# Attention with a gated FFN: halves of normalised x turned by DMA transposes instead of TensorE

**Profiler page.** The page is one execution under the profiler, slowest core; times in us unless marked ns, Lnnn a source line. Parts: engine busy times, 40 slices in busy tenths (PEclk is TensorE's granted clock), DMA queues, the critical chain, the costliest instruction groups (busy, mean ns, idle before and its releaser), DMA issues.

```text
span 397.3 us, 5070 instructions
## 1 busy us (share of the span) xinstructions
PE 382.7 (96%) x2028; PEld 194.5 (49%) x2028; DVE 225.5 (57%) x427; ACT 151.7 (38%) x254; POOL 85.7 (22%) x79
## 2 busy tenths in 40 slices
PE   9969997799999999999999999999999999999995
PEld 9624453354544446454544445454454446454444
DVE  4523638467845437578674435668765343665545
ACT  2365684663402333642222332553121333545101
POOL 0022231122201341222200332232200333223200
PEclk9998999999999999999999999999999999999999
DMA  8846344510122000000113000000011000000011
GB/s 260 271 136 220 108 128 165 156 42 2 53 81 79 1 2 0 2 0 0 54 53 107 2 0 2 1 2 0 0 54 53 2 1 2 0 0 2 0 53 54
DMA packets 14727, 21.31 MB, mean 54 GB/s; under 512 B 1392, under 2 KB 9328, under 8 KB 14704
## 3 DMA queue, kind: packets, MB, share of 16 engines
q1 hardware_dynamic: 14272, 20.98, 16.1%
q10 hardware_dynamic: 432, 0.02, 0.1%
HBM read 16.79 MB, written 4.19 MB: 53 GB/s over the span
## 4 chain that ended last, share of the span: by engine, by line
PE 85%; ACT 9%; DVE 5%; issue 1%; POOL 0%; ACTq 0%; DVEq 0%; POOLq 0%
PE psum L776 40%; PE psum L869 24%; PE psum L876 3%; PE psum L814 2%; DVE hidden L634 2%; PE psum L834 2%; DVE gate_act L629 2%; ACT gate_act L410 1%; PE psum L755 1%; PE psum L794 1%; PE psum L793 1%; PE psum L798 1%; ACT hid_hi L413 1%; ACT down_w L342 1%; ACT up_w L342 1%; PE psum L844 1%
## 5 line engine op out<-in xcount | busy, mean ns | idle before, releaser
L310 POOL TENSOR_TENSOR hid_lo<-hidden,hid_hi 128x512 f16<-128x512 f32 x56 | 65.6, 1171 | 256.3 <-ACT hid_hi L413 256.3
L629 DVE SCALAR_TENSOR_TENSOR gate_act<-gate_act,psum 128x512 f32<-128x512 f32 x56 | 38.5, 688 | 87.5 <-ACT gate_act L410 86.8
L869 PE MATMUL psum<-down_w,hid_hi 128*128 128x512 f16 (+1 forms) x238 | 85.8, 367 | 0.0
L869 PE MATMUL psum<-down_w,hid_lo 128*128 128x512 f16 (+1 forms) x238 | 85.7, 366 | 0.0
L413 ACT ACTIVATE hid_hi<-hidden 128x512 f16<-128x512 f32 x56 | 35.4, 632 | 88.8 <-DVE hidden L634 88.8
L776 PE MATMUL psum<-xn_hi,gate_w 128*128 128x512 f16 x224 | 58.0, 379 | 5.8 <-ACT up_w L342 5.2
L776 PE MATMUL psum<-xn_hi,up_w 128*128 128x512 f16 x224 | 58.4, 384 | 0.0
L776 PE MATMUL psum<-xn_lo,gate_w 128*128 128x512 f16 x224 | 58.3, 382 | 0.0
L776 PE MATMUL psum<-xn_lo,up_w 128*128 128x512 f16 x224 | 57.8, 381 | 0.0
L410 ACT ACTIVATE gate_act<-psum,tanh_scale 128x512 f32<-128x512 f32 x56 | 38.5, 687 | 48.6 <-PE psum L776 48.6
L418 ACT ACTIVATE probs<-probs 128x512 f32<-128x512 f32 (+1 forms) x17 | 10.3, 607 | 91.2 <-DVE probs L644 91.2
(11 more groups left out here) (121 smaller groups left out, 417.2 us busy)
## 6 DMA issues: line engine op xcount, KB each, us to landing
x_sb<-in_x SPq DMA_DIRECT2D x16, 256.0 KB, 2.9
out<-out_sb SPq DMA_DIRECT2D x15, 256.0 KB, 2.0
w_stage<-in_gate_t SPq DMA_DIRECT2D x7, 512.0 KB, 4.1
w_stage<-in_up_t SPq DMA_DIRECT2D x7, 512.0 KB, 5.3
w_stage<-in_down_t SPq DMA_DIRECT2D x8, 448.0 KB, 4.1
wqkv_sb<-in_wqkv SPq DMA_DIRECT2D x2, 384.0 KB, 7.5
wo_sb<-in_wo SPq DMA_DIRECT2D x1, 256.0 KB, 8.3
bo_row<-in_bo SPq DMA_DIRECT2D x1, 256.0 KB, 5.7
```

The lines of the kernel that those rows point to most:

```text
L310: nc.gpsimd.tensor_tensor(hid_lo[:, c, :], hidden[:, c % 2, :], hid_hi[:, c, :], ALU.subtract).then_inc(lo_made, 1)
L629: nc.vector.scalar_tensor_tensor(out=gate_act[:, c % 2, :], in0=gate_act[:, c % 2, :], scalar=1.0, in1=gate_bank(c), op0=ALU.add, op1=ALU. ...
L869: last = nc.tensor.matmul(down_bank(n, lo, hi), half[:, c, bass.ts(t, P)], down_w[:, c, lo:hi], start=(c == 0 and half is hid_hi), stop=(c ...
```

**Old kernel.**

| what | before |
|---|---|
| median of the runs | 398.88 us |
| the profiled execution: time, span in the trace | 399.16 us, 397.3 us |
| TensorE (PE) busy | 382.7 us, 96% of the span |
| VectorE (DVE), ScalarE (ACT), GpSimd (POOL) busy | 225.5, 151.7, 85.7 us |
| mean granted TensorE clock, of full speed | 0.995 |
| chain that ended last | PE 85%, ACT 9%, DVE 5% |
| DMA | 21.31 MB, 54 GB/s on average |

**Reference program.**

```python
xn = layernorm(x)                              # x: (4, 512, 512)
q, k, v = split(xn @ Wqkv + bqkv)              # each (4, 512, 128)
s = softmax(q @ k.T / sqrt(128)) @ v @ Wo + bo
hidden = silu(xn @ gate_w.T) * (xn @ up_w.T)   # (2048, 1792)
g = silu(hidden @ down_w.T)
out = x + s * g
```

**Modification.** For the batches 1 to 3, xn is first split as it lies, with its rows on the partitions: ScalarE casts `xn_rows_hi` in slots 12 and 13, and GpSimd subtracts `xn_rows_lo` after slot 13. Eight DMA transposes per batch, issued on SP's queue ahead of the output stores of the batch, write the turned halves into `xn_hi` and `xn_lo`. TensorE's transposes and the splits out of PSUM are gone for these batches. The small steps of the next batch's layernorm move from slot 12 and the end of slot 13 to slots 8 and 10, and the normalising itself to slots 12 and 13, two tiles each. Batch 0 is as before.

```diff
     SCORE_SLOTS = {7: (0, 1), 8: (2, 3)}
     NORMALIZE_SLOTS = {9: (0, 1), 10: (2, 3)}
     PT_SLOT, PV_SLOT = 11, 13
+    VARIANCE_SLOT, NEWTON_SLOT = 8, 10
+    APPLY_SLOTS = {12: (0, 1), 13: (2, 3)}
     def pieces(b):
...
         x_sb = sb("x_sb", [P, 2, TT, H], F32)
         xn = sb("xn", [P, TT, H], F32)
+        xn_rows_hi = sb("xn_rows_hi", [P, TT, H], F16)
+        xn_rows_lo = sb("xn_rows_lo", [P, TT, H], F16)
         xn_hi = sb("xn_hi", [P, 2, HC, S], F16)
         xn_lo = sb("xn_lo", [P, 2, HC, S], F16)
         stats = sb("stats", [P, TT, 6], F32)
...
             for g in range(4, len(GROUPS)):
                 load_weights(g)
+            def turn_xn(b):
+
+                for rows, turned, made, sent in ((xn_rows_hi, xn_hi, rows_hi_made, xhi_turned),
+                                                 (xn_rows_lo, xn_lo, rows_lo_made, xlo_turned)):
+                    for t in range(TT):
+                        sp.wait_ge(made, (b - 1) * TT + (t + 1))
+                        sp.dma_start_transpose(turned[:, b % 2, :, bass.ts(t, P)], rows[:, t, :]).then_inc(sent, 16)
+
             for b in range(B):
+                if b + 1 < B:
+                    turn_xn(b + 1)
                 for n, (t, lo, hi) in enumerate(pieces(b)):
                     sp.wait_ge(out_made, pieces_before(b) + n + 1)
                     sp.dma_start(out_tiles[b, t][:, lo:hi], out_sb[:, t, lo:hi]).then_inc(out_stored[t], 16)
...
                 nc.gpsimd.tensor_tensor(hid_lo[:, c, :], hidden[:, c % 2, :], hid_hi[:, c, :],
                                         ALU.subtract).then_inc(lo_made, 1)
+            def take_rows_lo(b):
+                if b > 1:
+                    pool.wait_ge(xlo_turned, (b - 1) * TT * 16)
+                for t in range(TT):
+                    pool.wait_ge(rows_hi_made, (b - 1) * TT + (t + 1))
+                    nc.gpsimd.tensor_tensor(xn_rows_lo[:, t, :], xn[:, t, :], xn_rows_hi[:, t, :],
+                                            ALU.subtract).then_inc(rows_lo_made, 1)
+
             for b in range(B):
                 for c in range(FC):
                     take_hidden_lo(b, c)
...
                         take_qk_lo(b, 0)
                     if c == K_SLOT:
                         take_qk_lo(b, 1)
+                if b + 1 < B:
+                    take_rows_lo(b + 1)
                 if b == 0:
                     pool.wait_ge(rows_loaded, 32)
                 add_bo(b)
         @block.scalar
         def _(act):
-            def take_xn_hi(b, bank):
+            def take_first_xn_hi():
                 for j in range(HC):
-                    act.wait_ge(xt_full, b * HC + (j + 1))
-                    nc.scalar.activation(xn_hi[:, b % 2, j, :], bank(j), ACT.Copy).then_inc(xhi_made, 1)
+                    act.wait_ge(xt_full, j + 1)
+                    nc.scalar.activation(xn_hi[:, 0, j, :], first_xt_bank(j), ACT.Copy).then_inc(xhi_made, 1)
+
+            def take_rows_hi(b, t):
+                if b > 1:
+                    act.wait_ge(xhi_turned, (b - 1) * TT * 16)
+                act.wait_ge(xn_made, b * TT + (t + 1))
+                nc.scalar.activation(xn_rows_hi[:, t, :], xn[:, t, :], ACT.Copy).then_inc(rows_hi_made, 1)
             def cast_weights(g):
                 kind, k = GROUPS[g]
...
             nc.scalar.activation(junk_h[:], gu_scale[:], ACT.Square,
                                  accum_out=square_parts[:, 2:3]).then_inc(gu_square_made, 1)
             cast_weights(0)
-            take_xn_hi(0, first_xt_bank)
+            take_first_xn_hi()
             act.wait_ge(scales_made, 2)
             for b in range(B):
...
                         take_pt_hi(b)
                     if c == PV_SLOT:
                         evacuate_o(b)
+                    if c in APPLY_SLOTS and b + 1 < B:
+                        for t in APPLY_SLOTS[c]:
+                            take_rows_hi(b + 1, t)
                 tanh_y(b, 0)
                 evacuate_attn(b)
                 tanh_y(b, 1)
-                if b + 1 < B:
-                    take_xn_hi(b + 1, next_xt_bank)
                 for n in range(2, len(pieces(b))):
                     tanh_y(b, n)
...
                     nc.vector.scalar_tensor_tensor(out=new, in0=rs_u[:, k, :], scalar=1.5, in1=old,
                                                    op0=ALU.add, op1=ALU.mult).then_inc(ln_step, 1)
-            def layernorm_apply(b):
+            def layernorm_apply(b, tiles):
                 dve.wait_ge(ln_step, (b + 1) * LN_STEPS)
-                if b:
-                    dve.wait_ge(xt_full, b * HC)
-                for t in range(TT):
+                if b == 1:
+                    dve.wait_ge(xt_full, HC)
+                if b > 1:
+                    dve.wait_ge(rows_lo_made, (b - 1) * TT)
+                for t in tiles:
                     nc.vector.tensor_scalar(xn[:, t, :], x_sb[:, b % 2, t, :], mean[:, t:t + 1], rstd[:, t:t + 1],
                                             ALU.subtract, ALU.mult).then_inc(xn_made, 1)
-            def take_xn_lo(b, bank):
+            def take_first_xn_lo():
                 for j in range(HC):
-                    dve.wait_ge(xhi_made, b * HC + (j + 1))
-                    nc.vector.tensor_tensor(xn_lo[:, b % 2, j, :], bank(j), xn_hi[:, b % 2, j, :],
+                    dve.wait_ge(xhi_made, j + 1)
+                    nc.vector.tensor_tensor(xn_lo[:, 0, j, :], first_xt_bank(j), xn_hi[:, 0, j, :],
                                             ALU.subtract).then_inc(xlo_made, 1)
             def scale_gate_up():
...
             nc.vector.tensor_tensor(gu_scale[:], gate_s_sb[:], up_s_sb[:], ALU.mult).then_inc(gu_scale_made, 1)
             layernorm_variance(0)
             layernorm_newton(0)
-            layernorm_apply(0)
+            layernorm_apply(0, range(TT))
             scale_gate_up()
-            take_xn_lo(0, first_xt_bank)
+            take_first_xn_lo()
             for b in range(B):
                 for c in range(FC):
...
                         normalize(b, u)
                     if c == PT_SLOT:
                         take_pt_lo(b)
-                    if c == PT_SLOT + 1 and b + 1 < B:
+                    if c == VARIANCE_SLOT and b + 1 < B:
                         layernorm_variance(b + 1)
+                    if c == NEWTON_SLOT and b + 1 < B:
+                        layernorm_newton(b + 1)
                     if c == PV_SLOT:
                         split_o(b)
-                if b + 1 < B:
-                    layernorm_newton(b + 1)
-                    layernorm_apply(b + 1)
+                    if c in APPLY_SLOTS and b + 1 < B:
+                        layernorm_apply(b + 1, APPLY_SLOTS[c])
                 if b == 0:
                     dve.wait_ge(rows_made, 1)
                 take_half_y(b, 0)
...
                 finish_tile(b, 0)
                 take_half_y(b, 1)
                 finish_tile(b, 1)
-                if b + 1 < B:
-                    take_xn_lo(b + 1, next_xt_bank)
                 for n in range(2, len(pieces(b))):
                     take_half_y(b, n)
                     finish_tile(b, n)
...
                         if t == TT - 1:
                             last.then_inc(xt_full, 1)
-            def transpose_next_xn(b):
-
-                pe.wait_ge(hidden_made, b * FC)
-                pe.wait_ge(xn_made, (b + 1) * TT)
-                for j in range(HC):
-                    if j >= 2:
-                        pe.wait_ge(attn_read, (b - 1) * HT + (j - 1))
-                    for t in range(TT):
-                        last = nc.tensor.transpose(next_xt_bank(j)[:, bass.ts(t, P)], xn[:, t, bass.ts(j, P)],
-                                                   identity[:])
-                    last.then_inc(xt_full, 1)
-
             def gate_chunk(b, c):
                 n = b % 2
                 if b == 0:
...
                 if c == 0 and b:
                     pe.wait_ge(attn_done, b * HT)
+                if c == 1 and b:
+
+                    pe.wait_ge(hidden_made, b * FC)
                 if b == 0 and c == 1:
                     pe.wait_ge(gu_norm_step, 1)
                 for bank, w in ((gate_bank(c), gate_w), (up_bank(c), up_w)):
                     if c >= 2:
                         pe.wait_ge(gact_made if w is gate_w else hidden_made, b * FC + (c - 1))
-                    for half, made in ((xn_hi, xhi_made), (xn_lo, xlo_made)):
+                    for half, made, turned in ((xn_hi, xhi_made, xhi_turned), (xn_lo, xlo_made, xlo_turned)):
+                        if b and c == 0 and w is gate_w:
+                            pe.wait_ge(turned, b * TT * 16)
                         for j in range(HC):
-                            if c == 0 and w is gate_w:
-                                pe.wait_ge(made, b * HC + (j + 1))
+                            if b == 0 and c == 0 and w is gate_w:
+                                pe.wait_ge(made, j + 1)
```

(7 more changed lines are left out.)

**Effect.** The edit saved 1.1% of the run time.

The changed kernel takes 394.41 us (median of four runs, 393.58 to 394.79) against 398.64 us before (four runs, one more than the three behind the 398.88 us above): a ratio of 0.9892 with a 95% interval of 0.9879 to 0.9904, a gain of 4.2 us by the medians and of 3.8 to 4.8 us by the interval.

The account below looks back on a forecast made before the run. The prediction took TensorE to bound the stretch where the change acts. From 398.88 us it took 3 x 1.75 = 5.25 us of transposes and added 0.2 us for extra work, giving 393.8 us, range 393.0 to 398.0 us.

Parts of the forecast that it names:

- The gain: TensorE at the batch ends: sixteen transposes of 1.75 us leave the path three times, at most 5.25 us gained.
- The layernorm moved to earlier slots: Next batch's layernorm steps on VectorE: no gain counted, since only the transposes change on TensorE.
- The DMA transposes: SP's queue: eight in a row at 2.9 us, begun at 93.5 us, end at 116.7 us.
- That margin: End of batch 0: DMA transposes done 3 us before batch 1 needs them at 119.74 us.
- The feared case: SP's queue: transposes of 4 us each end 5.8 us late, three times, 411 us; chance of slower by over 0.2%: 0.17.
- The charge for the work added: Slots 8 to 13: a few us more work on VectorE and ScalarE, charged at 0.2 us in all.
- The second bank: Slots 8 to 13: TensorE has another bank to go on with, so the added work is charged only 0.2 us.

**Why the prediction was right, and the term that was mis-sized.**

The prediction was 393.8 us, with a range of 393.0 to 398.0; the kernel took 394.41 us. The mechanism and the size of the gain were right, and one small charge was too low.

**The gain.** The prediction took the three groups of sixteen TensorE transposes, 1.75 us each, as the whole gain, since TensorE was busy without a gap around them. That is the main cause of the 4.2 us measured. With everything that turns xn left out (later batches reuse the halves of batch 0) the kernel took 392.86 us. At the end of batch 0 TensorE's stretch from down tile 0 to the next batch's first gate matmul was 26.78 us, against 28.52 us with only the layernorm moved and the transposes kept. The difference, 1.74 us, is one group. In the changed kernel the stretches of batches 1 and 2 are shorter by 1.74 and 1.75 us.

**The layernorm moved to earlier slots.** No gain was counted for it, rightly: alone it gave 399.03 us against 398.56, a ratio of 1.0009 (0.9997 to 1.0021).

**The DMA transposes.** The prediction bounded them by a plain 256 KB transfer, 2.9 us, one after the other, and had them done at 116.7 us, 3 us before batch 1 needs them at 119.74 us. That margin was misread: with the transposes gone from TensorE, batch 1 starts 1.75 us sooner, at 118.0 us, and by the prediction's own prices only 1.3 us were left. It did no harm, since the transposes were cheaper: 1.3 us of queue each, 2.5 us to land in the median, overlapping. They began earlier than assumed for the high rows (90.96 us), while the low rows were ready later (about 101.6 us in place of 99.4, since GpSimd waited 1.0 us for the high rows and VectorE and GpSimd held each other up), and all had landed 8 us ahead of their use. The feared case, transposes of 4 us in a row, did not come near; it was priced at 411 us, and with batch 1 due at 118.0 us it would have been 7.5 us late three times, 416 us. On this the Trainium skill, VectorE: DVE Perf Modes, section The three transpose paths, gives 1309 ns for one 128x128 bf16 block by DMA. Here a transpose of a 128x512 float16 tile, four such blocks, took the queue 1.3 us when issued back to back and landed 2.5 us after issue, so a price of 1309 ns per block would be too high for this tile.

**The charge for the work added.** Here the sum was mis-sized. The step was that VectorE and ScalarE get a few more microseconds in slots 8 to 13, "where TensorE has a second bank to go on with", charged at 0.2 us in all. In the traces it cost 0.89 us (a stretch of 27.67 against 26.78 us with that work left out), all at the end of batch 0. The second bank covers the gate and up chunks; the output projection has no such cover. It waits for one chain: the tanh of chunk 13, `hidden`, its cast, ScalarE's copy of the attention output, and VectorE's two halves of it, `oT_hi` and `oT_lo`. Down tile 0 is all that TensorE has meanwhile. The trace before already showed how much room there was: `oT_lo` was done 1.38 us ahead of the projection in batch 0 (95.73 and 97.11 us), but 3.34 us ahead in batch 1 (185.46 and 188.80 us), since in batch 0 ScalarE also casts the last weights. Two casts of rows in front of the tanh moved the chain by 1.03 us. Then `oT_lo` took 1.53 us in place of 0.69 because GpSimd was subtracting rows beside it. In the two later batches the same casts and the same 1.53 us are there, but `oT_lo` is still done 0.8 us ahead of the projection (186.60 and 187.37 us in batch 1). Holding GpSimd's subtractions back until `oT_lo` is made took 393.22 us; putting ScalarE's row casts of batch 0 behind the evacuation took 393.07 us; each ended the wait. With 0.89 in place of 0.2, and 398.64 us for the kernel before, the sum is 398.64 - 5.25 + 0.89 = 394.3 us, against 394.41 measured. That it comes so close is partly luck: single runs of one kernel spread by over 1 us.

**What to carry to other kernels.**

When an engine runs without a gap, as TensorE did here, work taken off it is gained for its full time, as long as the replacement lands before its first use. The margin can be bounded by the nearest transfers in the trace, but it must be counted to the time of first use after the change, which has moved forward by what was taken off. Then look at each place where that engine depends on a chain of other engines. Read the slack of that chain from the trace before, batch by batch, and set against it what the replacement puts in front of the chain and beside it. Here the first batch had the least slack, and it alone lost half its gain. Two delays of 1.03 and 0.84 us, each within or almost within the slack by itself, together made the wait. Where there is a choice, helper work for the next batch goes behind the last link of such a chain.

**What the hardware showed.**

VectorE's and GpSimd's subtractions hardly overlap. VectorE's `oT_lo`, with two inputs in SBUF, the on-chip memory, takes 0.69 us alone and 1.53 us when GpSimd's subtraction started before it. GpSimd's two subtractions in the changed kernel:

```profile
95.39 1.34 POOL L335 TENSOR_TENSOR xn_rows_lo<-xn,xn_rows_hi 128x512 f16<-128x512 f32 x1
...
96.69 1.60 POOL L335 TENSOR_TENSOR xn_rows_lo<-xn,xn_rows_hi 128x512 f16<-128x512 f32 x1
```

`oT_lo` was issued at 95.75 us and ended at 97.28. Its own 0.69 us would have begun at 96.59, about when GpSimd's first subtraction ended (96.69 is the start of the next), and that next one in turn took 1.60 us in place of 1.15. Had the two shared the time evenly, the first subtraction would have lasted until about 97.2 us, an estimate from 1.15 and 0.69 us; it had ended by 96.73. That it took 1.34 us and not 1.15 is not explained. The Trainium skill, SBUF — State Buffer, section SBUF: two separate sides, says that such a pair shares one port pair as "an exclusive lock, not a bandwidth split", so that the later one blocks until the earlier has ended. The trace agrees within 0.15 us: the remaining 0.98 us of GpSimd's operation plus 0.69 us make 1.67 us, against 1.53 measured, and with GpSimd held back it was 0.69 us in all four batches.

The slowing is not limited to two inputs. VectorE's normalising of two tiles, with one tensor as input, took 1.00 us at 87.99 us and 1.83 us at 97.20 us, where GpSimd's second subtraction was running.
